# Where VectorE evicts the matrix-squaring blocks within the steps of a two-graph LSTM

**Profiler page.** How to read it: one execution, slowest core, us unless ns; L and a number is a source line. 1 busy time by engine, 2 the same in 40 slices (tenths; PEclk the granted TensorE clock), 3 DMA queues, 4 the chain that set the end, 5 groups by cost and what they waited for, 6 DMA issues and landing times.

```text
span 333.0 us, 5059 instructions; the slowest of 8 cores (330.4 to 333.0 us)
## 1 busy us (share of the span) xinstructions
PE 309.6 (93%) x1677; PEld 221.7 (67%) x1677; DVE 214.3 (64%) x765; ACT 201.4 (60%) x431; POOL 89.0 (27%) x143
## 2 busy tenths in 40 slices
PE   8899999999889999999997999889998999899992
PEld 7776666666443337685575979767675886677872
DVE  0989876864568767522335364764327898799866
ACT  1659787674468865652634454655318348999850
POOL 0748786551000002200001010021002131086562
PEclk9999999999999999999999999989999999999997
DMA  6799500000000000000000000000000008800001
GB/s 194 207 322 318 218 2 2 0 2 0 0 0 0 2 2 0 0 0 2 0 0 0 2 1 0 2 1 0 2 1 0 2 0 197 184 2 3 0 3 63
DMA packets 4393, 14.43 MB, mean 43 GB/s; under 512 B 656, under 2 KB 1168, under 8 KB 3984
## 3 DMA queue, kind: packets, MB, share of 16 engines
q1 hardware_dynamic: 4368, 14.12, 14.8%
HBM read 10.45 MB, written 0.52 MB: 33 GB/s over the span
## 4 chain that ended last, share of the span: by engine, by line
PE 74%; ACT 13%; DVE 7%; DMA 2%; issue 1%; POOL 1%; POOLq 0%; DVEq 0%; ACTq 0%
PE PS L490 9%; PE PS L1530 9%; PE PS L1515 8%; PE PS L1586 8%; PE PS L426 8%; PE PS L428 7%; PE PS L427 7%; ACT SM L811 4%; PE PS L442 4%; ACT PT L823 4%; PE PS L1599 4%; DMA front<-in_front 2%; PE PS L434 2%; ACT GA L711 2%; PE PS L1726 1%
## 5 line engine op out<-in xcount | busy, mean ns | idle before, releaser
L370 POOL TENSOR_TENSOR AFFINE<-VE,MHALF 128x4 f32<-128x4 f32 (+3 forms) x34 | 31.3, 921 | 105.8 <-DVE NMEAN L344 75.0
L490 PE MATMUL PS<-powers 128*128 128x512 f32 x160 | 47.8, 431 | 4.5 <-DVE powers L549 1.6
L711 ACT ACTIVATE GA<-PS,GB 128x128 f32<-128x128 f32 (+3 forms) x72 | 27.5, 427 | 29.0 <-PE PS L1599 16.6
L426 PE MATMUL PS<-mats,hnL 128*128 128x512 f32 x88 | 40.8, 464 | 1.9 <-DVE hnL L1162 1.6
L490 PEld LDWEIGHTS PS<-powers 128*128 128x128 f32 x160 | 29.0, 193 | 15.0 <-issue 4.6
L428 PE MATMUL PS<-mats,hnH 128*128 128x512 f32 x88 | 34.6, 393 | 0.0
L427 PE MATMUL PS<-mats,hnH 128*128 128x512 f32 x88 | 34.4, 391 | 0.0
L396 ACT ACTIVATE hn<-XR,AFFINE 128x128 f32<-128x128 f32 x56 | 23.2, 486 | 14.7 <-POOL AFFINE L383 14.6
L1515 PE MATMUL PS<-aggS,W 128*128 128x512 f32 x64 | 30.0, 593 | 0.0
L1530 PE MATMUL PS<-hr,W 128*128 128x512 f32 x64 | 28.8, 605 | 0.0
L670 ACT ACTIVATE hr<-H,AFF 128x512 f32<-128x512 f32 x32 | 24.3, 808 | 4.4 <-PE PS L1530 4.2
(11 more groups left out here) (261 smaller groups left out, 638.2 us busy)
## 6 DMA issues: line engine op xcount, KB each, us to landing
XR<-in_x SPq DMA_DIRECT2D x7, 512.0 KB, 12.8
W<-in_blocks SPq DMA_DIRECT2D x1, 3008.0 KB, 26.3
powers<-qk SPq DMA_DIRECT2D x12, 128.0 KB, 2.4
mats<-qk SPq DMA_DIRECT2D x12, 128.0 KB, 2.5
front<-in_front SPq DMA_DIRECT2D x1, 1112.5 KB, 7.2
adjN<-in_adjN SPq DMA_DIRECT2D x1, 1024.0 KB, 13.1
ROW<-in_rows SPq DMA_DIRECT2D x1, 704.0 KB, 17.9
X<-in_x SPq DMA_DIRECT2D x1, 512.0 KB, 8.2
```

What stands on the lines that cost most here:

```text
L370: g.tensor_tensor(ln_of(RSTD, j), ln_of(VE, j), MHALF[:, 0:LN_TILES[j]], ALU.pow).then_inc(ln_rstd, 1)
L426: t.matmul(ps, low[:, m, :], matH[:, m, :], start=start and m == 0, stop=False)
L490: last = t.matmul(bank(EIG[n % 2]), eig_src(s)[:, m, r * P:(r + 1) * P], eig_src(s)[:, m, :], start=m == 0, stop=m == NT - 1)
L711: a.activation(GA[:, k, gate, 0:width], gate_bank(k, n, gate), ACT.Tanh if gate == 2 else ACT.Sigmoid, bias=GB[:, 4 * (p - 1) + gate:4 * ( ...
```

**Starting point.**

- time, median of 3: 334.63 us (334.31 to 335.03)
- profiled execution: 334.79 us, span 333.0 us on its slowest core
- spans of the 8 cores: 330.4 to 333.0 us
- PE busy: 309.6 us (93% of the span)
- DVE busy: 214.3 us (64%)
- ACT busy: 201.4 us (60%)
- chain that ended last: PE 74%, ACT 13%, DVE 7%
- the LSTM on core 1: about 157 to 218 us; PE busy 56.0 of 61 us

**Task.**

```python
def step(carry, x_t):                        # layer 1, for p = 1, 2, 3, 4
    h, c = carry
    g = x_t @ Wih.T + h @ Whh.T + bias
    i, f, gg, o = jnp.split(g, 4, axis=-1)
    c = jax.nn.sigmoid(f) * c + jax.nn.sigmoid(i) * jnp.tanh(gg)
    h = jax.nn.sigmoid(o) * jnp.tanh(c)
    return ((h, c), None)
...
for p in range(1, MAX_SKIP + 1):             # the last h of each window goes back into h
    nw = Tv // p
    wins = h[:, :nw * p, :].reshape(Bv * nw, p, Hd)
    last = _lstm_last(Wih[p - 1], Whh[p - 1], bih[p - 1], bhh[p - 1], wins)
    h = h.at[:, jnp.arange(nw) * p + (p - 1), :].set(last.reshape(Bv, nw, Hd))
...
eig = jnp.linalg.eigvalsh(L)                 # layer 3
lam_max = eig[-1] + 1e-08
L_norm = 2.0 * L / lam_max - jnp.eye(N)
```

**Change tried.** VectorE's order in the LSTM. Before, the evictions due in a slot stood ahead of that graph's cell state. After, they stand behind the cell state and ahead of the output state of the same graph. The number of instructions and what each computes stay as they were; TensorE's and ScalarE's programs are unchanged. (`LSTM_HALVES` ends in three zeros, so the evictions of slots 18 and 19 are empty in both kernels.)

```diff
                 def lstm():
                     for n in range(len(CELLS)):
                         if n:
+                            lstm_blocks(2 * n - 1)
                             hidden(1, n - 1)
+                        cell_state(0, n)
                         lstm_blocks(2 * n)
-                        cell_state(0, n)
                         if n == len(CELLS) - 1:
                             dve_trace(dve, NORMED[1])
                         hidden(0, n)
-                        lstm_blocks(2 * n + 1)
                         cell_state(1, n)
                     dve_total(dve, NORMED[1])
                     x_added(1, 0, 0)
```

**Forecast.** TensorE was taken to bound the LSTM, busy 56 of 61 us. The terms 1.1 + 0.2 + 0.4 + 0.1 = 1.8 us, less 0.1 for overlaps, gave 336.3 us, range 335.4 to 337.2, slower with 0.88.

**Effect.** Slower: a run takes 0.9% more time than it did.

| | before | after |
|---|---|---|
| time, median of 4 | 334.47 us | 337.24 us (337.19 to 337.72) |
| ratio | | 1.009, 95% interval 1.0066 to 1.0114 |
| profiled execution, its span | 334.79 us, 333.0 us | 337.21 us, 335.4 us |
| spans of the 8 cores | 330.4 to 333.0 us | 333.1 to 335.4 us |
| PE busy | 309.6 us | 311.4 us |

The kernel became slower by 2.8 us, or 0.9%, just above the predicted range of 335.4 to 337.2 us.

What follows compares the result with a forecast made beforehand.

Steps and rivals of the forecast that it cites:

- No gain from earlier cell states: LSTM: ScalarE's tanh waits in program order behind gates TensorE delivers late, so an earlier cell state gains nothing.
- One reading: LSTM: VectorE waits 18.5 us for ScalarE's tanh ahead of output states; the change fills that idle time with evictions.
- The rival: Slowest core: earlier tanh removes about half of TensorE's 2.5 us output-state waits, late block costs 0.4: 333.8 us; faster, 0.04.
- The late eviction of block 19: Ahead of block 20: three second-graph cell-state instructions go first, 1.1 us more on the chain, plus some 0.2 us stretch.
- a stretch by GpSimd's window copy: Ahead of block 19's eviction: GpSimd's copy runs beside the cell state and may stretch its instructions, some 0.2 us.
- The sum: LSTM chain: 1.1 + 0.2 + 0.4 + 0.1 = 1.8 us, less 0.1 for small overlaps, giving 336.3 us.
- the forecast's 1.7: Whole kernel: the predicted loss, 1.8 us less 0.1 for small overlaps.
- The late eviction of block 23, ahead of block 24: Behind a cell state it ends near 196.3 us, so block 24 and the next cell's gates start about 0.4 us late.
- The extra 0.1 us for the other evictions: Block 20's and other evictions have slack of 0.7 us or more, or nobody waits; one may cost 0.1 us.

**Why the prediction had the direction right and the size too small.**

**The main cause.** The kernel lost 2.8 us because one eviction, that of the last block of a squaring (block 19), came to stand behind the second graph's cell state. TensorE can't start the next squaring (block 20) without it, and its pause there grew from 1.59 to 3.15 us. That cost 1.56 us, and with the longer pause the granted clock fell from 1.00 to 0.50 (2.4 to 1.2 GHz) on every core, late in the pause or within 0.8 us behind it, which cost another 0.7 to 1.1 us on seven cores and about 1.7 us on the one where it stayed low longer. With this eviction alone put back and the other eleven left moved, the kernel took 334.08 us, and the kernel before 333.99 us on the same chip; with this eviction alone moved it took 336.96 us. With seven idle matmuls in the pause, so that block 20 started as late but TensorE idled for only 1.55 us, the clock stayed up and the kernel took 335.97 us.

**No gain from earlier cell states: right.** The prediction said that ScalarE's tanh stands in program order behind gates that TensorE delivers late, so that an earlier cell state gains nothing. VectorE's total wait for the tanh ahead of the output states it keeps in a buffer was 18.5 us before and 19.0 us after (ahead of the others 9.3 and 11.0 us), and up to the pause at 177 us each output state starts at the same time behind the first cell state, to 0.03 us. With block 19's eviction put back, and so eleven evictions behind their cell states, the output states up to cell (3,1) start as before, to 0.03 us. One reading was wrong: the change fills no idle time, as the evictions stood between the same two output states before. The rival, a gain from about half of TensorE's waits for output states, put these at 2.5 us; they sum to 2.9 us (1.7 and 1.2) in core 1's waits before and to 2.6 us (1.6 and 1.0) in core 4's after, and no gain came.

**The late eviction of block 19: right in place, and the late start sized 0.25 us too small.** It put 1.1 us for three cell-state instructions and 0.2 us for a stretch by GpSimd's window copy, which now ran beside them instead of beside the eviction. Measured were 1.1 and 0.43 us: the second instruction took 0.85 us beside the copy and 0.42 us with the copy held back. The trace of the kernel before had such a pair to size this from, 19 us further on: the same instruction (L1210) on 128x170 took 0.33 us alone and 1.00 us beside a window copy.

```profile
195.57 0.33 DVE L1210 TENSOR_TENSOR FC<-GA,CC 128x170 f32<-128x170 f32 x1
...
197.16 0.86 POOL L915 COPY XW<-LG 128x384 f32<-128x384 f32 x1 [14.00 <-DVE LG L1219]
197.21 1.00 DVE L1210 TENSOR_TENSOR FC<-GA,CC 128x170 f32<-128x170 f32 x1
```

The Trainium skill, page "SBUF — State Buffer", section "Who interferes with whom", says that a VectorE instruction with two SBUF inputs contends with a GpSimd instruction that reads SBUF. The trace agrees: this instruction has two such inputs (GA and CC). The eviction, which reads PSUM, took 0.74 us beside the same copy before and 0.74 us without it after.

**The step that failed: a pause was priced as its length only.** The sum had no term for TensorE's clock. A pause of 1.59 us had left it at 1.00; at one of 3.15 us it fell to 0.50, and on the slowest core block 21's four matmuls took 1.93 us instead of 1.29. The missing term was measured in two ways: with seven idle matmuls in the pause the output state of cell (3,0) started 0.7 to 1.7 us sooner than in the changed kernel (the ratio to the kernel before went from 1.009 to 1.0061, about 1 us, with intervals that overlap); and with GpSimd's copy held back, where every core paused for 2.71 us, the six cores whose clock fell were 1.0 to 1.1 us behind the two whose clock did not. The other errors cancelled, which was luck: 1.55 us for block 19 instead of 1.3, and 0.2 us at most for block 24 and the rest instead of 0.5. With the pause filled and the clock up, the kernel took 2.0 us more than the kernel before (335.97 beside 333.99 us), near the forecast's 1.7. The Trainium skill, page "TensorE: Matmul & The Clock Gate", section "Part 1: The HAM clock gate (the "warmup" mystery)", says that a clock gate gives the array 1.2 or 2.4 GHz by how busy it has lately been. The rows agree as far as they go: the clock fell at the pauses of 3.15 and, on six cores, 2.71 us, and no core showed less than 1.00 there where the pause was 1.53 to 1.59 us.

**The late eviction of block 23, ahead of block 24: right in kind, 0.4 us predicted, 0.15 to 0.2 us measured.** It did end late, but the matmuls ahead of it in TensorE's queue ended only 0.3 us after the start time that the prediction counted from (a pipelined start in the timeline stands ahead of the end of the group before it), so part of the delay was not real. The extra 0.1 us for the other evictions did not show: with block 19's eviction put back, all that was left at the end of the LSTM was 0.1 us.

**What stays open.** Near 216 to 222 us, at the end of the LSTM, the clock falls a second time on some cores. It did so on one of eight cores in the profiled execution before and on four of eight after, and the core that the time is taken from is the slowest one: the four with the second fall had spans of 335.1 to 335.4 us, the three that fell once and for the usual length 333.1 to 333.7 us. TensorE's pauses ahead of it are alike in both kernels (0.84 and 0.42 us before, 0.79 and 0.42 us after), and no run isolated it. It is not tied to the whole change: it came on two cores with block 19's eviction alone moved, on one with the pause filled, and on none with block 19's eviction put back or with the copy held back. In the profiled executions the core with the second fall is the slowest one before too (333.0 us, the others 330.4 to 331.5), so like compared with like gives 2.1 to 2.4 us. Why the second fall comes more often in the changed kernel, and how much of the 2.8 us it makes, stays open.

**What to carry to other kernels.**

When work is moved behind something else on a helper engine, look for the one item in it that the bounding engine waits for; here eleven evictions together cost 0.1 us by the end of the LSTM, and the twelfth, on which a whole squaring waits, nearly everything. A filler should stand behind a producer only if its own consumer comes later than that producer's end. And if a change lengthens a pause of TensorE, price the matmuls behind it at the lower clock too: here 1.56 us of pause became 2.3 to 3.2 us.

**What the runs showed of the hardware.**

- Pauses of TensorE of 1.53 to 1.59 us left the granted clock at 1.00 on all cores; at one of 3.15 us it fell to 0.50 on all eight in two kernels, and at one of 2.71 us on six cores of eight, so that equal programs on one chip come out differently. It fell between 1.1 us ahead of the pause's end and 1.2 us behind it.
- In the changed kernel the fall cost 0.7 us on the four cores where it came 0.6 to 0.8 us behind the pause, and 1.1 us on three where it came in the pause or at its end.
- A VectorE product of two SBUF tiles of 128x256 took 0.42 us alone and 0.85 us beside GpSimd's copy of 128x340, one of 128x170 took 0.33 and 1.00 us beside a copy of 128x384, and the copy of 128x340 took 0.75 us beside VectorE's products. With the eviction from PSUM beside it the copy took 0.63 us, and the eviction kept its 0.74 us.
